# A decoder layer on one core: a rearranged lead-up, thirteen extra products on TensorE, and a last block's norm on VectorE

**Trace summary.** One profiled execution on the slowest core, in us unless ns is written; L12 is line 12 of the kernel. 1 busy time (PEld: TensorE's weight loads), 2 busy tenths in 40 slices (PEclk: granted clock), 3 DMA queues, 4 the chain that ended last, 5 costly groups with the idle time before them and its releaser, 6 DMA issues.

```text
span 701.1 us, 15223 instructions
## 1 busy us (share of the span) xinstructions
PE 648.0 (92%) x5442; PEld 491.7 (70%) x5442; DVE 558.9 (80%) x1237; ACT 400.7 (57%) x750; POOL 529.0 (75%) x616
## 2 busy tenths in 40 slices
PE   4586999999999999999999999999999999999881
PEld 2264677777777878777777778777777778777651
DVE  6847887969879797969879797969878797967752
ACT  3524457483856667483846667483756667484542
POOL 6653758889798878888798878888798878845542
PEclk9557999999999999999999999999999999999995
DMA  6994535244433626244443526244433625021000
GB/s 191 260 253 127 181 104 197 86 137 145 147 144 120 201 90 210 88 132 147 150 145 122 199 90 215 83 147 144 138 144 114 206 91 190 11 94 46 16 15 15
DMA packets 55914, 93.49 MB, mean 133 GB/s; under 512 B 5400, under 2 KB 43160, under 8 KB 53784
## 3 DMA queue, kind: packets, MB, share of 16 engines
q1 hardware_dynamic: 55840, 92.53, 41.0%
HBM read 74.95 MB, written 17.04 MB: 131 GB/s over the span
## 4 chain that ended last, share of the span: by engine, by line
PE 43%; DVE 32%; POOL 11%; issue 10%; ACT 2%; DMA 1%; DVEq 0%; SPq 0%; POOLq 0%; ACTq 0%
DVE hid L853 9%; PE ps_moe L995 6%; DVE hid_l L833 5%; PE ps_moe L998 5%; PE ps_moe L996 4%; DVE o_tok L803 4%; PE ps_hid L975 4%; PE ps_hid L977 4%; POOL hid_l L505 4%; PE ps_hid L976 4%; DVE ln_st L819 3%; POOL ln_rs L470 3%; PE ps_at L1004 3%; DVE smax L785 2%; PE ps_soft L1025 2%
## 5 line engine op out<-in xcount | busy, mean ns | idle before, releaser
L853 DVE SCALAR_TENSOR_TENSOR hid<-ps_hid,gates 128x512 f32<-128x512 f32 x256 | 175.7, 686 | 97.6 <-POOL hid_l L505 72.3
L634 ACT ACTIVATE hid_h<-hid 128x512 fp32r<-128x512 f32 x256 | 160.8, 630 | 160.7 <-DVE hid L853 158.8
L505 POOL TENSOR_TENSOR hid_l<-hid,hid_h 128x512 fp32r<-128x512 f32 x128 | 165.4, 1292 | 82.1 <-ACT hid_h L634 52.5
L995 PE MATMUL ps_moe<-hid_h,wout_h 128*128 128x512 f32 x256 | 115.1, 450 | 0.0
L975 PE MATMUL ps_hid<-x1h,win_h 128*128 128x512 f32 x256 | 109.2, 427 | 5.5 <-issue 4.6
L998 PE MATMUL ps_moe<-hid_l,wout_h 128*128 128x512 f32 x256 | 103.0, 402 | 2.2 <-DVE hid_l L833 1.2
L977 PE MATMUL ps_hid<-x1l,win_h 128*128 128x512 f32 x256 | 101.4, 396 | 0.0
L976 PE MATMUL ps_hid<-x1h,win_l 128*128 128x512 f32 x256 | 101.3, 396 | 0.0
L996 PE MATMUL ps_moe<-hid_h,wout_l 128*128 128x512 f32 x256 | 100.1, 391 | 0.0
L833 DVE TENSOR_TENSOR hid_l<-hid,hid_h 128x512 fp32r<-128x512 f32 x128 | 98.9, 772 | 0.5 <-ACT hid_h L634 0.2
L489 POOL TENSOR_TENSOR picked<-picked 128x1024 f32<-128x1024 f32 (+4 forms) x80 | 86.2, 1077 | 4.7 <-DVE picked L813 0.8
(11 more groups left out here) (114 smaller groups left out, 1035.1 us busy)
## 6 DMA issues: line engine op xcount, KB each, us to landing
gates<-gate_dram SPq DMA_DIRECT2D x16, 2048.0 KB, 7.5
k_heads<-k_dram SPq DMA_DIRECT2D x64, 96.0 KB
q_stack<-q_dram SPq DMA_DIRECT2D x16, 384.0 KB, 3.5
k_stack<-k_dram SPq DMA_DIRECT2D x16, 384.0 KB, 3.6
q_heads<-q_dram SPq DMA_DIRECT2D x64, 96.0 KB
xt<-in_x_t SPq DMA_DIRECT2D x16, 256.0 KB, 3.3
k_dram<-k_parts SPq DMA_DIRECT2D x16, 256.0 KB, 2.0
q_dram<-q_parts SPq DMA_DIRECT2D x16, 256.0 KB, 2.0
```

The source lines that it names most:

```text
L505: nc.gpsimd.tensor_tensor(hid_l[:, c % HB, :], hid[:, c % HB, :], hid_h[:, c % HP, :].bitcast(F32), ALU.subtract).then_inc(low_odd, 1)
L634: nc.scalar.activation(hid_h[:, c % HP, :], hid[:, c % HB, :], ACT.Copy).then_inc(high_done, 1)
L853: nc.vector.scalar_tensor_tensor(out=hid[:, c % HB, :], in0=ps_hid[c % 2][:], scalar=0.0, in1=gates[:, s.eu, c // 2, :], op0=ALU.max, op1= ...
L995: nc.tensor.matmul(ps_moe[:], wout_h[:, w], hid_h[:, c % HP, :], start=(c == 0), stop=False)
```

**Old kernel.**

- median of 3 runs: 701.19 us
- profiled execution, its own time: 702.94 us
- span of the profile: 701.1 us
- PE busy: 648.0 us (92%)
- DVE busy: 558.9 us (80%)
- POOL busy: 529.0 us (75%)
- ACT busy: 400.7 us (57%)
- PE busy in 40 slices, in tenths: 4586999999999999999999999999999999999881
- PEclk in 40 slices, in tenths: 9557999999999999999999999999999999999995

**Task.**

```python
def attn(x):                                  # 16 heads of 8
    q, k, v = (proj(W, b) for W, b in ((Wq, bq), (Wk, bk), (Wv, bv)))
    scores = einsum('bqhd,bkhd->bhqk', q, k) / sqrt(8) + alibi_bias
    return einsum('bhqk,bkhd->bqhd', softmax(scores), v).reshape(B, L, D) @ Wo.T + bo

def xattn(x, weights, ensembles):             # 8 experts, 128 -> 256 -> 128
    h = relu(einsum('edi,bsi->bsed', proj_in, x))
    o = einsum('eid,bsed->bsei', proj_out, h)
    gate = einsum('bks,bkse->bse', weights, one_hot(ensembles, 8))   # k of 64
    return einsum('bsei,bse->bsi', o, gate)

def ffn(x):
    idx = argmax(log_softmax(logits) - log(-log(u)))
    return x @ W[idx] + b[idx]

x = layernorm(x + attn(x))
x = layernorm(x + xattn(x, ctx_512, itok))
x = layernorm(x + ffn(x))
```

**Modification.**

- Lead-up, TensorE: six, five, one and one products of `wk` with the x tile (`fill`) go into PSUM banks whose content nobody reads. The last tile of attention times values gets a bank of its own, so it does not wait until VectorE has read the first three. Keys and queries of block 2 use other banks and other places in the order. Step 0's first expert product no longer waits for `kl_done` and `ql_done` of block 2; the first output product waits for `ql_done`.
- Lead-up, VectorE: `choose_first` and three gate picks move forward; the masking of the eight ffn matrices (`choose_ffn`) moves out of the lead-up into slots 4 and 5 of step 0, and the two sums behind it from slots 4 and 6 to 7 and 9.
- Lead-up, SyncE: `send_max(0)` is issued before the last quarter of the weights and before x of block 0.
- Step 15 (`lag` = 3): the second half of block 14's finish moves three slots later, the `y` scaling excepted.
- Step 16: the two scalings of the last block's norms move from ScalarE to VectorE, and TensorE and the store wait tile by tile on their own semaphores.

```diff
-SETUP_BIAS, SETUP_MAX, SETUP_IN, SETUP_OUT, SETUP_END = 1, 3, 12, 14, 18
+SETUP_MAX, SETUP_BIAS, SETUP_IN, SETUP_OUT, SETUP_END = 2, 3, 12, 14, 18
...
+        self.lag = 3 if t == NB - 1 else 0
...
-                for n in range(2, 4):
-                    load_w(n, w_out)
+                load_w(2, w_out)
+                send_max(0)
+                load_w(3, w_out)
                 sp.dma_start(xtok[:, 0, :, :], x_tok[0]).then_inc(ld_xtok[0], 16)
-                send_max(0)
...
-                    if s.finish and c == X2_SLOT:
+                    if s.finish and s.t < NB and c == X2_SLOT + s.lag:
                         scale_out(1, s.fb, x2)
-                    if s.finish and c == X2T_SLOT:
+                    if s.finish and c == X2T_SLOT + s.lag:
...
-                    if s.fixed == 0 and c in (4, 6):
-                        sum_ffn(c // 2 - 2)
+                    if s.fixed == 0 and c in (4, 5, 7, 9):
+                        {4: lambda: choose_ffn(0), 5: lambda: choose_ffn(1), 7: lambda: sum_ffn(0), 9: lambda: sum_ffn(1)}[c]()
...
+                    if s.t == NB and c == X2_SLOT:
+                        scale_last(1, x2)
...
+            def scale_last(n, dst):
+
+                dve.wait_ge(ln_shifted[n], NB)
+                for j in range(NT):
+                    nc.vector.tensor_scalar(dst[:, j, :], ln_x[:, n, j, :], ln_rs[:, n, j:j + 1], ln_shift[:, n, j:j + 1],
+                                            ALU.mult, ALU.add).then_inc(last_tile[n - 1], 1)
...
+                dve.wait_ge(s_rows, 16)
+                dve.wait_ge(s_pick, 1)
+                choose_first()
+                for n in range(PICKV):
+                    pick_expert(at(-2), PICKP + n)
                 nc.vector.memset(q_heads[0:ROWS, :, :, :], 0.0).then_inc(s_zero, 1)
...
-                for n in range(PICKV):
-                    pick_expert(at(-2), PICKP + n)
                 dve.wait_ge(s_rest, 16)
                 dve.wait_ge(s_setp, SETUP_P)
                 bias()
-                choose_first()
...
                 normalise(s, 0)
-                normalise(s, 1)
+                dve.wait_ge(otok_done, 1)
+                normalise(s, 1, ps_hid[0])
...
-                low(ps_hid[0], kl, kh, bks, kh_done, 2, kl_done)
-                choose_ffn()
+                low(ps_pf, kl, kh, bks, kh_done, 2, kl_done)
                 x1_low(0, 0)
...
-                    pe.wait_ge(kl_done, 3)
-                    pe.wait_ge(ql_done, 3)
                 hidden(s, 0)
...
                         pe.wait_ge(s_set, SETUP_OUT)
+                        pe.wait_ge(ql_done, 3)
...
-                if j == 3:
+                if j == 3 and s.t >= 0:
                     pe.wait_ge(otok_done, 2 * s.ab + 1)
...
+            def fill(n, bank):
+
+                for _ in range(n):
+                    nc.tensor.matmul(bank[:], wk, xt[:, 1, :], start=True, stop=True)
+
             def ramp():
...
                 keys(1, 1, ps_hid[0])
                 asks(1, 1, ps_hid[1])
+                fill(6, ps_soft[0])
                 for j in range(8):
                     score(0, 0, j)
...
                 max_turned()
+                pe.wait_ge(ql_done, 2)
+                fill(5, ps_hid[1])
                 logit(s, 0)
...
-                weigh(s, 3)
+                weigh(s, 3, ps_hid[0])
                 score(1, 1, 0)
                 score(1, 1, 1)
+                fill(1, ps_hid[1])
...
                 values(1)
-                pe.wait_ge(kl_done, 2)
-                keys(2, 0, ps_hid[0])
-                for j in range(2, 6):
-                    score(1, 1, j)
+                score(1, 1, 2)
+                score(1, 1, 3)
+                pe.wait_ge(vals_done, 2)
+                keys(2, 0, ps_pf)
+                score(1, 1, 4)
+                score(1, 1, 5)
+                pe.wait_ge(rows_done, 1)
+                asks(2, 0, ps_moe)
+                fill(1, ps_hid[1])
                 pe.wait_ge(ln_out[0], 1)
                 tiles_t(ps_at, lambda j: x1[:, 0, j, :], pe_x1t)
-                pe.wait_ge(ql_done, 2)
-                asks(2, 0, ps_hid[1])
```

More of the change, by code:

```diff
@@ L242, in decoder_layer @@
         s_setp = sem("s_setp")
-        s_zero = sem("s_zero")
+        s_zero, s_pick = sem("s_zero"), sem("s_pick")
         s_sett = sem("s_sett")
@@ L286, in decoder_layer @@
         pe_x2t, x2t_done, x2b_done, pe_ffn = sem("pe_x2t"), sem("x2t_done"), sem("x2b_done"), sem("pe_ffn")
+        last_tile = [sem("last_tile1"), sem("last_tile2")]
         stored = sem("stored")
@@ L447, in step @@
                 if s.finish:
-                    sp.wait_ge(ln_out[2], s.fb + 1)
+                    if s.t < NB:
+                        sp.wait_ge(ln_out[2], s.fb + 1)
+                    else:
+                        sp.wait_ge(last_tile[1], NT)
                     sp.dma_start(out[s.fb], y).then_inc(stored, 16)
@@ L541, in step @@
                         rstd(1, s.fb)
-                    if s.finish and c == X2B_SLOT:
-                        pool.wait_ge(ln_out[1], s.fb + 1)
+                    if s.finish and c == X2B_SLOT + s.lag:
+                        if s.t < NB:
+                            pool.wait_ge(ln_out[1], s.fb + 1)
+                        else:
+                            pool.wait_ge(last_tile[0], NT)
                         if due(s.fb):
@@ L556, in step @@
                             last_sum(s)
-                    if s.finish and c == RSTD2_SLOT:
+                    if s.finish and c == RSTD2_SLOT + s.lag:
                         rstd(2, s.fb)
@@ L665, in step @@
                         out_turned(s.ab)
-                    if s.finish and c == Y_SLOT:
+                    if s.finish and s.t < NB and c == Y_SLOT:
                         scale_out(2, s.fb, y)
@@ L713, in ramp @@
                 keep_vals(s)
-                high(ps_hid[0], kh, bks, pe_k, k_out, 2, kh_done)
+                high(ps_pf, kh, bks, pe_k, k_out, 2, kh_done)
                 scale_out(0, 0, x1[:, 0, :, :])
                 x1_high(0, 0)
-                high(ps_hid[1], qh, bqs, pe_q, q_out, 2, qh_done)
+                high(ps_moe, qh, bqs, pe_q, q_out, 2, qh_done)
             ramp()
@@ L723, in _ @@
         def _(dve):
-            nc.vector.memset(pick[:], 0.0)
+            nc.vector.memset(pick[:], 0.0).then_inc(s_pick, 1)
             nc.vector.memset(k_heads[0:ROWS, :, :, :], 0.0).then_inc(s_zero, 1)
@@ L761, in choose_last, with choose_ffn @@
                 did(nc.vector.tensor_scalar(choice[:, 10, :], iota, pick[:, 4:5], None, ALU.is_equal))
-            def choose_ffn():
+            def choose_ffn(n):
                 dve.wait_ge(s_ffw, 32)
-                for n in range(2):
-                    part = ff_all[:, 4 * n:4 * n + 4, :]
-                    did(nc.vector.tensor_tensor(part, part, choice[:, 10, 4 * n:4 * n + 4].unsqueeze(2).broadcast_to([P, 4, 2 * D]), ALU.mult))
+                part = ff_all[:, 4 * n:4 * n + 4, :]
+                did(nc.vector.tensor_tensor(part, part, choice[:, 10, 4 * n:4 * n + 4].unsqueeze(2).broadcast_to([P, 4, 2 * D]), ALU.mult))
             def sum_ffn(n):
@@ L787, in maximum, with normalise @@
                                         ALU.max).then_inc(max_done, 1)
-            def normalise(s, n):
+            def normalise(s, n, bank=ps_at):
                 first, tiles = REGIONS * n, (REGIONS, NT - REGIONS)[n]
                 dve.wait_ge(pe_pv, NT * s.ab + first + tiles)
-                acc = ps_at[:, 0:tiles * H // 2 * VH].rearrange("p (j m b x) -> p j m b x", j=tiles, b=2, x=HD + 1)
+                acc = bank[:, 0:tiles * H // 2 * VH].rearrange("p (j m b x) -> p j m b x", j=tiles, b=2, x=HD + 1)
                 nc.vector.reciprocal(rden[:, 0:tiles], acc[:, :, :, :, HD]).then_inc(rden_done, 1)
@@ L840, in step @@
                         dve.wait_ge(ln_stat[1], s.fb + 1)
-                    if s.finish and c == VAR2_SLOT:
+                    if s.finish and c == VAR2_SLOT + s.lag:
                         dve.wait_ge(ln_stat[2], s.fb + 1)
@@ L879, in step @@
                             normalise(s, n)
-                    if s.finish and c == SUM_SLOT:
+                    if s.t == NB and c == X2_SLOT:
+                        scale_last(1, x2)
+                    if s.finish and c == SUM_SLOT + s.lag:
                         dve.wait_ge(pe_ffn, s.fb + 1)
@@ L886, in step @@
                                                 x2b[:], ALU.add).then_inc(ln_sum[2], 1)
-                    if s.finish and c == STAT_SLOT:
+                    if s.finish and c == STAT_SLOT + s.lag:
                         stats(2, s.fb)
@@ L900, in step @@
                         x1_low(s.ab, s.au)
+                    if s.t == NB and c == Y_SLOT:
+                        scale_last(2, y)
                     if s.experts and c % 2 == 1 and c in LOW_LAST:
                         low_part(s, c - 1)
+            def scale_last(n, dst):
[3 more added lines that the diff above has]
```

(22 more changed lines are left out.)

**Effect.** Run time went up by 1.4%.

The changed kernel takes 710.7 us (median of 4 runs, 708.87 to 715.2) against 701.83 us for the kernel before; the ratio is 1.0135, with a 95% interval of 1.0106 to 1.0164. It is slower by about 9 us, where about 12 us less was forecast. The profiled execution took 710.42 us, with a span of 708.6 us.

What follows compares the result with a forecast made beforehand. Latency was taken as the bound: chains of waits in the lead-up and in the last block's norms, the fourteen full steps between untouched. Savings of 10 + 2 us gave 689.5 us, range 685.0 to 695.0.

Steps and rivals of the forecast that it cites:

- this exchange: Lead-up and step 0: the masking, 2.58 us, leaves the lead-up's chain; step 0 gives 2 us back for it.
- The first expert product: End of the lead-up: expected at 51 to 53 us instead of 62.2, about 10 us earlier.
- The 1 to 2 us that step 0 was to gain: Step 0: gains 1 to 2 us if it starts at the full clock.
- The clock term: Lead-up, 30 to 40 us: extra products keep TensorE's clock up, saving some 3 us, and 1 to 2 more behind.
- the saved wait of 2.23 us: Lead-up: the last tile's wait of 2.23 us for VectorE goes.
- The small VectorE operations moved forward: Lead-up: a small VectorE operation takes 2.08 us on the chain; moved forward, the maxima begin about 2 us earlier.
- GpSimd's first norm: Lead-up: stands behind block 1's gate sum, ending at 45.6 us; holds over 12 us of savings to about 10.
- VectorE's scaling in the last block: Last block's norms: scaling on VectorE with tile-by-tile waits saves about 1 us each of two times.
- The later finish in step 15: Step 15: the finish moved later saves up to 1 us.
- The adverse case: Lead-up to step 1: clock falls, logits over 2 us late, late sums hold block 1's gates; about 704 us, slower 0.03.

**Why the prediction was wrong.**

- **Main cause.** Moving the masks and sums of the ffn matrices from the lead-up and slots 4 and 6 into slots 4, 5, 7 and 9 of step 0 makes the kernel slower. With this move alone on the kernel before it took 711.82 us against 701.63; with all of the change but this move it took 699.9 us, a ratio of 0.9967 (0.9954 to 0.998), where the whole change took 710.7. The step of the prediction that failed is this exchange: it had put the move down as 2.58 us saved in the lead-up for 2 us given back in step 0. The runs show a loss of 10 to 11 us. It has two parts, told next; the split between them is good to about 1 us.
- **First way, a late transfer (5.6 us).** The ffn matrices lie in block 1's gate buffer, so the 2 MB of gates wait for the last sum: they went out at 93.46 us instead of 80.87. The keys of block 3 then took 9.63 us to land, SyncE's in-order list held the row maxima from 108.0 to 111.17 us, TensorE idled for 4.07 us, and its clock came back at 0.50. With the matrices loaded into other memory, masks and sums in the same slots, the kernel took 705.06 us instead of 710.7. Between the traces of the changed kernel and of the one with masks and sums put back, 6.3 us arise in this wait and behind it.
- **Second way, a longer step 0 (5.2 us).** From 705.06 us down to the 699.9 us with masks and sums put back; in the two traces just named, 4.5 us. About 1.0 us of the 4.5 stands ahead of any moved work, with the clock that falls while TensorE waits for the row maxima of block 1 (next point). The rest is VectorE's time in the wrong slots. In front of slot 5 VectorE waits anyway: it was idle for 1.83 us there before, behind a sum of 1.96 us that so cost nothing, and for 3.22 us after. In slots 7 and 9 the sums (1.91 and 1.93 us) have no such wait in front of the next hidden product: TensorE idled for 3.74 us ahead of turning the attention's output, against 1.41 us with the sums put back, and the two sums cost 2.0 and 1.5 us. With both masks in slot 4 and both sums in slot 6 the kernel took 702.99 us.
- **The first expert product was the wrong milestone.** The prediction took it at 51 to 53 us, 10 us earlier, and counted its gain as the kernel's. It came at 56.36 us, 5.86 us earlier. The logits of step 0 stood only 2.9 us earlier (66.73 against 69.67 us), as they wait for row maxima sent behind other transfers: with the first product at 54.44, 56.36 and 58.49 us in three kernels, they began at 67.08, 66.73 and 67.23 us. A start before 58 us bought nothing. The 1 to 2 us that step 0 was to gain by starting at the full clock went the same way: it did start at 1.00 (56 to 60 us), but TensorE waited for these logits for 6.18, 3.91 and 0.64 us in the three kernels, its clock behind the two longer waits was 0.50, and the weighing behind them began at 72.01, 70.94 and 69.92 us. With the move alone on the kernel before, the first product came 3.0 us earlier, and the products behind the weighing began 1.9 us later (76.22 against 74.28 us).
- **The clock term (3 us, and 1 to 2 behind it) was not gained.** The clock did rise, 0.83 from 20 to 30 us and 0.80 from 30 to 40, from 0.50, but it was back at 0.50 from 40 to 44 us. The 32 products of the last weighing took 1.41 us instead of 1.90. But the scores of block 1 stand in TensorE's list ahead of turning block 0's attention, and waited 4.75 us for their keys until 41.01 us. Without the thirteen products those scores began at 40.85 us at a clock of 0.50, and the first expert product came at 54.35 us, 2.0 us earlier than with them. The same transfer swallowed the saved wait of 2.23 us: block 0's attention was ready at 38.3 us, and turned at 43.87 us.
- **Two smaller terms of the lead-up.** The small VectorE operations moved forward were to let the maxima begin about 2 us earlier; they began 1.3 us earlier (17.79 against 19.12 us). The prediction held the gain to 10 us because GpSimd's first norm stands behind its gate sum. It does, but the gate sum never held it: GpSimd was idle for 6.26 us between the two before and for 5.41 us after. What held this stretch was the transfer of the keys.
- **Right, but small:** VectorE's scaling in the last block. From the start of the last output product to the end of the span it is 19.68 us before and 18.01 us after, 1.7 us saved where 2 were expected. Only TensorE waits tile by tile there; the store of the result waits for all four tiles. The later finish in step 15, expected to save up to 1 us, costs 1.2 us: so much longer is the stretch from the store of block 13 to the last output product in each of the five traces that have it (30.43 to 30.46 us) than in each of the three that do not (29.25 to 29.27 us). The totals do not resolve it, 699.13 us without it against 699.9 us with it.
- **The adverse case** of the prediction, about 704 us, had named the gates held up by the late sums, and tied them to a clock that falls in the lead-up. The clock was 0.83 where the five extra products run (20 to 30 us), and the gates were late all the same; with the move alone, on the kernel before, they went out at 96.46 us. Its 704 us left out both the longer step 0 and the lower clock after the wait, and its chance of 0.03 was far too small for a delay that follows from the order of the lists.

**What to carry to other kernels.**

Before you move work out of a lead-up, ask what waits for its end besides its reader: here a buffer's next tenant, a 2 MB transfer, and behind that every later transfer of the same in-order list. Put moved work where its engine waits, as in front of slot 5 here, and count an earlier start as a gain only if the next thing that all engines wait for comes earlier too; here the start that came too early only lengthened a wait, and the clock fell in it. Extra products that hold the clock up pay only if TensorE's own time sets the end of that stretch; where a transfer does, as here, they gain nothing, and one that stands behind the wait costs its own length (2.08 us here).

**What the hardware showed that was not expected.**

- The same 384 KB write of keys (two transfers) was followed by its dependent read after 2.4 us with the queue free (91.73 to 94.14 us, before) and after 10.1 us behind 2 MB of gates (95.88 to 105.94 us, after).
- One idle stretch of 4.07 us ended with 4 us of full work at a clock of 0.50; from the wait to the first store of a result the changed kernel took 36.48 us (115.77 to 152.25), the kernel with masks and sums put back 34.38 us (107.08 to 141.46). The wait so cost about 2.1 us more after it had ended.
- Idle stretches of nearly one length, at the same place of step 0, did not end at the same clock. In the changed kernel TensorE was idle for 3.74 us until 89.00 us, and the clock was 1.00 from 88 to 96 us; with the matrices in other memory it was idle for 3.79 us until 90.09 us, and the clock was 0.51 from 92 to 96 us; without the extra products it was idle for 3.75 us, and the clock was 0.52 from 88 to 92 us. One trace does not tell what such a gap costs.
